# Turns of the identity in TensorE's waits, in a two-layer decoder

## The edit

A helper turns the 128x128 identity a given number of times into PSUM that the stage does not use at that moment. Eleven places call it; nobody waits for its result.

```diff
+def keep_busy(nc, to, ident, times):
+
+    for _ in range(times):
+        nc.tensor.transpose(to, ident[:], ident[:])
...
@@ normalise
             def _(pe):
+                keep_busy(nc, turned[GROUPS - 1][:, 0, 0:P], ident, 16 if arrived is None else 56)
                 for g in range(GROUPS):
...
@@ state_space
                     pe.wait_ge(wide_loaded, 16)
+                    keep_busy(nc, out_ps[GROUPS - 1][:, 0, 0:P], ident, 22)
                     for g in range(GROUPS):
...
                         last.then_inc(out_ready, 1)
+                    pe.wait_ge(X_ready, 1)
+                    keep_busy(nc, out_ps[0][:, 0, 0:P], ident, 22)
...
@@ attend_context
                     last.then_inc(values_ready, 1)
+                    keep_busy(nc, turned[0][:, 0, :], ident, 34 if v == 0 else 18)
                 pe.wait_ge(values_kept, 3)
...
@@ route_to_two
                     find(1)
+                    keep_busy(nc, count[:, P:2 * P], ident, 56)
...
+                    keep_busy(nc, answer_ps[:, 0:P], ident, 8)
                     turn(0, 0)
                     first_product(0, 0, 0)
...
@@ attend_heads
+                    keep_busy(nc, mixed_ps[:, 0:P], ident, 44)
                     pe.wait_ge(masks_made, 2)
...
@@ experts_choose
                 def _(pe):
+                    keep_busy(nc, turned[0][:, 0, :], ident, 18)
                     pe.wait_ge(wg_ready, 1)
...
                             last.then_inc(turned_ready, 1)
+                        keep_busy(nc, slot_ps[:].rearrange("p g a c q v -> p (g a c q v)"), ident, 8 if n < 4 else 14)
                         if n == 4:
...
                     last.then_inc(table_ready, 1)
+                    keep_busy(nc, turned[1][:, 0, :], ident, 80)
...
+                    keep_busy(nc, answer_ps[0][:, 0, 0:P], ident, 6)
                     turn(0, 0, 0)
                     for e in range(E):
```

## What the kernel has to compute

```python
x = _layernorm(x + state_space(x))             # products, a convolution, a scan of 16 states
x = _layernorm(x + attend(x, ctx, ctx))        # 1601 context rows, softmax, W_out
x = _layernorm(x + route(x))                   # best 2 of 8 experts per token
x = _layernorm(x + self_attention(x))          # a sequence of one: values alone matter
x = _layernorm(x + attend_heads(x, ctx, ctx))  # 16 causal heads
x = _layernorm(x + choose(x))                  # each of 8 experts takes its best 256 tokens

def choose(x_flat):
    scores = (x_flat @ Wg.T).T
    top_vals, token_idx = top_k(scores, 256)
    token_w = softmax(top_vals)
    xg = x_flat[token_idx]
    h = silu(einsum('eic,ehc->eih', xg, W1)) * einsum('eic,ehc->eih', xg, W3)
    y = einsum('eih,ech->eic', h, W2) * token_w[..., None]
    return zeros_like(x_flat).at[token_idx].add(y)
```

## Where the time went without the edit

| | us |
|---|---|
| median of three runs | 1971.98 (1970.54 to 1972.75) |
| profiled execution | 1967.69, span 1966.0 |
| TensorE matmul busy | 1673.3 (85%) |
| VectorE busy | 1132.5 (58%) |
| ScalarE busy | 893.1 (45%) |
| GpSimd busy | 597.5 (30%) |
| longest waits of TensorE: first normalisation, normalisation after routing, heads' rounds for a transfer | 20.2, 19.1, 11.7 |

### Profiler output for the unedited kernel

The page is one execution under the profiler, slowest core; times in us unless marked ns, Lnnn a source line. Parts: engine busy times, 40 slices in busy tenths (PEclk is TensorE's granted clock), DMA queues, the critical chain, the costliest instruction groups (busy, mean ns, idle before and its releaser), DMA issues. The chain is left out here.

```text
span 1966.0 us, 30635 instructions
## 1 busy us (share of the span) xinstructions
PE 1673.3 (85%) x9903; PEld 1146.0 (58%) x9904; DVE 1132.5 (58%) x2032; ACT 893.1 (45%) x1666; POOL 597.5 (30%) x451
## 2 busy tenths in 40 slices
PE   5988999999867999779999956699997999983593
PEld 3347777777656999569999954233332333352583
DVE  5557787878653444531111134787886888777213
ACT  2467777777403333534443422146664565641111
POOL 0009999999901110013333311110000001000241
PEclk9889999999988999889999978789998999985797
DMA  2005656565514000256777831520202002004264
GB/s 79 3 11 110 122 115 123 112 124 112 119 43 189 0 0 0 78 186 204 230 210 223 230 87 31 200 59 3 59 2 60 2 3 59 2 2 150 64 181 122
DMA packets 92930, 182.11 MB, mean 93 GB/s; under 512 B 14770, under 2 KB 54028, under 8 KB 87292
## 3 DMA queue, kind: packets, MB, share of 16 engines
q1 hardware_dynamic: 67020, 136.76, 21.5%
q0 software_dynamic: 25792, 43.85, 12.6%
HBM read 120.13 MB, written 31.09 MB: 77 GB/s over the span
## 5 line engine op out<-in xcount | busy, mean ns | idle before, releaser
L1980 DVE TENSOR_REDUCE heads_partial<-heads_round 128x1 f32<-128x401 f32 (+11 forms) x715 | 368.8, 576 | 81.4 <-PE heads_round L1884 45.3
L590 POOL TENSOR_TENSOR mamba_read<-mamba_state,mamba_c_all 128x1024 f32<-128x1024 f32 x128 | 323.7, 2748 | 153.3 <-DVE mamba_state L570 151.9
L1964 ACT ACTIVATE heads_probs<-heads_scores 128x1024 f32<-128x1024 f32 (+4 forms) x296 | 259.5, 917 | 218.3 <-PE heads_scores L1912 218.1
L570 DVE TENSOR_TENSOR_SCAN mamba_state<-mamba_decay,mamba_a_log,mamba_ring 128x512 f32<-128x512 f32 x192 | 230.9, 1262 | 57.8 <-ACT mamba_decay L533 32.9
L1884 PE MATMUL heads_round<-heads_k,heads_q 96*128 96x401 bf16 (+11 forms) x715 | 229.1, 361 | 24.8 <-DMA heads_q<-heads_q 11.7
L533 ACT ACTIVATE mamba_decay<-mamba_dt,mamba_rate 128x512 f32<-128x512 f32 x256 | 184.4, 720 | 104.2 <-DVE mamba_state L570 99.9
L477 PEld LDWEIGHTS mamba_ring<-mamba_diag_b,mamba_x 128*128 128x128 f32 x1536 | 180.0, 192 | 26.2 <-issue 21.7
L1884 PEld LDWEIGHTS heads_round<-heads_k,heads_q 96*128 96x128 bf16 x715 | 63.5, 98 | 219.9 <-DVE heads_partial L1980 157.1
L477 PE MATMUL mamba_ring<-mamba_diag_b,mamba_x 128*128 128x128 f32 x1536 | 181.2, 275 | 2.2 <-issue 2.2
L1912 PE MATMUL heads_scores<-heads_q,heads_k 99*128 99x512 bf16 (+4 forms) x592 | 165.4, 362 | 4.8 <-issue 4.8
L1864 POOL TENSOR_SCALAR_AFFINE_SELECT heads_probs<-heads_probs 128x512 f32<-128x512 f32 (+1 forms) x52 | 33.0, 634 | 436.9 <-ACT heads_probs L1964 436.9
(11 more groups left out here) (463 smaller groups left out, 2673.3 us busy)
## 6 DMA issues: line engine op xcount, KB each, us to landing
route_W<-in_L_ffn_W_dram SPq DMA_DIRECT2D x39, 1024.0 KB, 5.0
mamba_inner<-mamba_read POOLq DMA_DIRECT2D x56, 512.0 KB, 5.4
mamba_c_all<-mamba_spread SPq DMA_DIRECT2D x64, 256.0 KB, 3.3
heads_q<-heads_q SPq DMA_DIRECT2D x20, 384.0 KB, 5.4
heads_k<-heads_k SPq DMA_DIRECT2D x20, 300.2 KB, 8.3
route_b<-in_L_ffn_b_dram SPq DMA_DIRECT2D x39, 128.0 KB, 3.2
choice_W<-in_L_ffn_W1T_dram SPq DMA_DIRECT2D x8, 512.0 KB, 3.7
choice_W<-in_L_ffn_W3T_dram SPq DMA_DIRECT2D x8, 512.0 KB, 4.6
```

Of the source, the lines that this page charges most:

```text
L570: nc.vector.tensor_tensor_scan(state[p % STATES][:, u % PAIR, :], decay[u % DECAYS][:], ring[:, slot_of_unit[u] % RING, :], carry[:, n, m: ...
L590: nc.gpsimd.tensor_tensor(read[p % READS][:], state[p % STATES][:], c_all[k % 2][:].unsqueeze(1).broadcast_to([P, PAIR, C]), ALU.mult).the ...
L1964: nc.scalar.activation(probs[u % 2][0:m, 2 * p:2 * p + 2, c:512], scores[p][0:m, :, c:512], ACT.Exp, scale=SCALE).then_inc(probs_ready, 1)
L1980: V.reduce_max(partial[:, j * GT + t, c:c + 1], source[:, 0:size], AX_X).then_inc(piece_done, 1)
```

## Measured

Change in run time: -0.25%.

The change takes 1964.90 us, the kernel before 1969.31 us (medians of 20 runs each): ratio 0.9975, 95% interval 0.9965 to 0.9986. The ratio on record is not the quotient of the two medians, which lie 4.4 us apart; where a gain is given beside a ratio, it is the ratio's share of the median before, here 4.9 us. The forecast had 11 us, counted from 1971.98 us, the median of the first three runs, which lies 2.7 us above that of all 20. The profiled execution of the change spans 1961.5 us, with a mean granted clock of 0.948 (0.928 before).

The account below looks back on a forecast made before the run. TensorE's clock was taken to set the time where it works through its own queue. 14 us at stake, less 1.2 and 2 us lost to overlong turns, left about 11 us gained: 1961 us, range 1951 to 1969.

Parts of the forecast that it names:

- The turns raise the clock: At TensorE's waits, identity turns let the products behind find the clock at full rate; 14 us at stake.
- The worst case named: Turns never raise the clock: the 80 hold the experts back by 11 us, time about 1986 us; slower 0.05.
- The choice's score product: Last stage, 16 products of double width: 6.9 instead of 9.65 us, 2.7 us at stake.
- The experts and the last pass: First gate product 3.62 instead of 5.33 us, 1.7 at stake; lost: 2 us to the 80 turns, 1.2 to the 14.
- The output product: State space's output product, 128 at full rate: 27.6 us instead of 30.31, 2.7 us at stake.
- About as much again: Seams around the attention to the context, the routing and the heads: an estimated 7 us more at stake.
- Little for the normalisations: The normalisations themselves: little gain, since VectorE paces their turns; no size given.

Follow-up runs that it names:

- the shorter turns: The change with fewer or no turns where they ran past the wait: 1963.52 us beside 1967.63 for the kernel before, ratio 0.9975.

## Afterwards

### Why the prediction was right in direction and range, and wrong in size

**What the outcome comes from.** The change has three groups of turns, and they do not pull the same way. Those at the head of the normalisations, alone in the kernel, gave a ratio of 0.9975 (0.9962 to 0.9987), 4.9 us; those of the last stage, alone, 0.9987 (0.9976 to 0.9999), 2.6 us; the six between them, alone, 1.0025 (1.0012 to 1.0039), 4.9 us lost. With the six taken out the kernel took 1959.02 us, ratio 0.9955 (0.9940 to 0.9970), 8.9 us less than before. The whole change took 1964.90 us for 1969.31, ratio 0.9975, 4.9 us less. So of the 6 us that are missing from the expected 11, about 4 were lost to the six in the middle. One by one the groups add up to 2.6 us gained; that differs from the measured 4.9 by less than the intervals. That the time lies in the range forecast is in part luck: 7 us were expected of four of the six places that lose, and little of the normalisations, whose turns gain 4.9 us alone.

**The turns raise the clock: right.** The 80 turns of the change began at a granted clock of 0.50 (1823.3 to 1826.3 us) and ended at 1.00 (1829.3 to 1834.3 us). The worst case named, that they never do, is ruled out. The Trainium skill (TensorE: Matmul & The Clock Gate, Part 4: PE-mode transpose) says that full clock does not engage for transposes. These 80 float32 turns disagree, and the measurement decides.

**The choice's score product: right.** The forecast took 2.7 us off this product, which VectorE's passes wait for; it fell from 9.65 to 7.13 us, and VectorE's passes began 2.5 us sooner after it (8.59 for 11.12).

**The experts and the last pass: right.** The forecast set 1.7 us of a faster first gate product of the experts against 2 us of delay from the 80 turns in the wait for their rows. It measured 1.64 us gained and 1.8 us of delay, of which 0.7 are six further turns ahead of the rows, which the forecast did not count. With the turn of the rows, also faster, the time from the token list to the second product fell from 15.88 to 15.56 us. The 14 turns behind the last pass held up the found level by 0.8 us (1.2 forecast), and the counts behind it, now at full clock, gave that back.

**The output product: the term was too large.** 2.7 us were forecast for the state space's output product falling from 30.31 to 27.6. It fell to 28.09, but 22 turns ahead of it (4.01 us in the change, at a granted clock of 0.63) held its start back. From the first gated tile to the next statistics 38.91 us pass in each of the three traces with the 22 turns, 39.96 before: 1.05 us gained. With 11 turns it was 40.10.

**"About as much again" at the context, the routing and the heads: the step that failed.** 7 us of gain were estimated there from seams of the same look, without setting against them what their turns cost. The six turns in the middle, these four places and the two around the output product, cost 4.9 us alone by the ratio and 2.2 by the medians; added to the normalisations' turns they took the time from 1964.38 to 1969.69 us. The traces show three places where they cost time:
- The 8 ahead of the routed experts begin when TensorE enters the stage, with the turns of the experts' rows next in its queue, and take 1.85 to 1.94 us at a granted clock of 0.50 to 0.53. From the end of the found table (the last product ahead of the experts) to the rows' turns 12.15, 12.43 and 13.07 us pass in the three traces with the 8, and 9.34 to 11.07 in the five without.
- The 44 ahead of the heads' rounds take 6.5 to 7.7 us, where the wait for the transfer would have ended sooner: 28.70 to 29.61 us from the heads' product to the first round in the three traces with them, 26.32 to 27.39 in the four without. The rounds behind them give back 0.3 us only (38.3 for 38.6).
- The context's 34 and 18 buy what is already paid for: its first scores take 5.07 to 5.18 us in every trace that has either them or the normalisations' turns (6.63 before). And the stage behind is 0.8 to 1.2 us longer in the four traces that have them, 180.2 to 180.7 us for 179.5; all of it lies ahead of the second maximum, which comes 12.6 to 13.0 us after the first, for 11.8 without them.

In the trace of the six alone, all that they gain and lose at these seams up to the heads' scores, the output product included, nets to 1.6 us lost. Where the rest of their 4.9 us lies is not shown.

**"Little for the normalisations": wrong as well, the other way.** Their turns of the tiles were taken for paced by VectorE. At the lower clock TensorE set the pace itself: 32 of them behind the routing took 5.5 to 6.2 us in the three traces without turns ahead and 4.4 to 4.7 in the five with them. That the normalisations' turns gain 4.9 us alone is measured. Whether a seam keeps its gain hangs on the product right behind it. Behind the state space's and the context's normalisation, in the change and then with the normalisations' turns alone:

```profile
595.29 8.83 PE L779 MATMUL ctx_scores<-ctx_w_outT,ctx_contextT 128*128 128x256 f32 x32 [1.80 <-PEq L41]
810.78 8.57 PE L1093 MATMUL route_banks<-xT,route_rw 128*8 128x512 f32 x16 [1.92 <-PEq L41]
```

```profile
598.04 7.14 PE L776 MATMUL ctx_scores<-ctx_w_outT,ctx_contextT 128*128 128x256 f32 x32 [1.80 <-PEq L41]
812.88 7.03 PE L1089 MATMUL route_banks<-xT,route_rw 128*8 128x512 f32 x16 [1.92 <-PEq L41]
```

Behind the routing it is 3.60 us in the change and 1.97 with the normalisations' turns alone. So the slow stretch moved into the product behind at all three seams of the change, and at none of them without the turns in the middle. The two other traces of this kind agree: all but the last stage's turns 8.83, 8.65 and 3.62 us, the change without its six in the middle 7.14, 7.03 and 1.97. From the statistics to the end of these products the three seams are together 3.2 and 3.5 us shorter than before without the six, and 1.0 and 1.1 us longer with them. That difference, 4.2 to 4.6 us, is nearly as large as what the six cost beside the normalisations' turns in the timed runs. Whether the six bring it about, or the chance of an execution, is open: with the shorter turns only the product behind the context was slow (8.67 us).

**What the two traces alone would have told wrongly.** The change's trace is 4.5 us shorter than the one before, and the heads' long loop, where nothing was changed, is 5.1 us shorter. The kernel with the last stage's turns alone, which is the same up to there, has 2.6 us less there too. Over all eight traces the loop takes 468.0 to 473.4 us, in no order that follows the turns. So the reasons above stand on the timed runs and on differences that repeat in every trace with and without a part.

### What to carry to other kernels

In this kernel, work that keeps TensorE's clock up paid where TensorE's own queue set the pace behind the wait, and cost time where it outlasted the wait. At half clock it takes about twice as long: 8 turns took 1.85 to 1.94 us at a granted clock of 0.50 to 0.53, 14 took 1.73 at 1.00. Count each site by itself: what ends the wait, when, and who paces the work behind. Where several sites share a gain, take them out in groups and time them, as one group can hide that another loses.

### What the runs showed of the hardware

- The granted clock follows the work with a delay. Behind the routing, before, turns ran at 0.58 after 19.09 us of idle, and the product after the next, short wait of 1.78 us at 1.00. In the change, with turns of the identity ahead, the same places had 0.98 and 0.67: the two change roles. It need not be so: with the normalisations' turns alone the product kept its 1.97 us.
- A busy engine is not always granted full clock. A product of the state space that reads 16 rows ran for 25 us without a gap at 0.50 in the kernel before, as its windows show, and at 0.50 to 0.51 in the seven others:

```profile
85.00:110.00 25.00, 25.00 (x30) 9.50 (x29) 9.40 (x4) 13.68 (x8) 0.00 (x0) 0.50 0.00 0
```

- The same code takes different times in different executions. The heads' loop took 468.0 to 473.4 us in eight traces. The Trainium skill (TensorE: Matmul & The Clock Gate, Part 1: The HAM clock gate) says of the start of a kernel that how many products run at half clock varies from run to run with the clock gate's phase. Whether the spread here comes from that, no run shows: over 1302 to 1736 us the granted clock was 0.96 to 0.98 in all eight.
- The 56 turns in the 20 us wait ahead of the first normalisation, where the clock stood at 1.00 anyway, did not help. The first gated tile came at 546.4 to 549.0 us in the five traces with them and at 545.6 in the three without. In the two latest of them, 547.9 and 549.0, the first product behind that normalisation took 29.3 and 29.4 us, 27.7 in all others. The cause of the rest is open.
